# A cross-attention, tree-attention and expert kernel: the loop over tiles written out, tree mixing in four quarters of the array, other orders on all engines

**Profiler page.** How to read it: one execution, slowest core, us unless ns; L and a number is a source line. 1 busy time by engine, 2 the same in 40 slices (tenths; PEclk the granted TensorE clock), 3 DMA queues, 4 the chain that set the end, 5 groups by cost and what they waited for, 6 DMA issues and landing times.

```text
span 1200.9 us, 34872 instructions
## 1 busy us (share of the span) xinstructions
PE 1054.7 (88%) x11656; PEld 814.2 (68%) x11656; DVE 884.6 (74%) x2929; ACT 960.6 (80%) x2220; POOL 824.3 (69%) x871
## 2 busy tenths in 40 slices
PE   3788999999999999899998999989998999999864
PEld 2566777767677777676767777767776777777632
DVE  3237888887787878777876887768886787888763
ACT  2459888888988888689886888978886988888652
POOL 0136777787877777678775687857766877776755
PEclk9799999999999999999998999999999999999866
DMA  5000000000000000000000000000000000000000
GB/s 138 17 13 3 12 13 16 15 15 15 16 15 11 6 15 15 17 15 15 14 4 14 15 15 15 15 4 15 15 15 16 15 15 10 8 15 19 1 3 5
DMA packets 36588, 18.98 MB, mean 16 GB/s; under 512 B 13520, under 2 KB 36144, under 8 KB 36400
## 3 DMA queue, kind: packets, MB, share of 16 engines
q1 hardware_dynamic: 36400, 16.58, 5.2%
HBM read 14.47 MB, written 2.10 MB: 14 GB/s over the span
## 4 chain that ended last, share of the span: by engine, by line
PE 52%; DVE 18%; issue 14%; POOL 7%; ACT 6%; SPq 1%; POOLq 1%; DMA 0%; DVEq 0%; ACTq 0%
PE psXT L379 10%; PE psF L542 7%; PE psXT L453 5%; PE psF L564 5%; PE psXT L361 5%; POOL feat L1028 5%; DVE cand L914 4%; PE psXT L427 3%; DVE best L909 3%; DVE best L919 3%; PE psXT L440 3%; PE psXT L343 2%; DVE path L850 2%; PE psXT L280 1%; ACT xn L639 1%
## 5 line engine op out<-in xcount | busy, mean ns | idle before, releaser
L1044 POOL TENSOR_TENSOR wsum<-wsum,mw 128x1024 f32<-128x1024 f32 x192 | 452.3, 2356 | 9.1 <-DVE mw L943 5.9
L943 DVE SCALAR_TENSOR_TENSOR mw<-psF,cut,ew 128x1024 f32<-128x1024 f32 x256 | 324.9, 1279 | 81.8 <-ACT ew L743 80.1
L743 ACT ACTIVATE ew<-psF,lnz 128x1024 f32<-128x1024 f32 x256 | 287.2, 1123 | 23.8 <-PE psF L542 21.1
L658 ACT ACTIVATE p<-psXT,negmax 128x128 f32<-128x128 f32 x512 | 180.7, 371 | 4.9 <-DVE negmax L816 4.5
L542 PE MATMUL psF<-sel,usT 128*128 128x512 f16 x512 | 158.5, 393 | 25.5 <-DVE gT L954 15.3
L995 POOL TENSOR_TENSOR p<-p,rrow 128x512 f32<-128x512 f32 x128 | 130.2, 1036 | 15.7 <-DVE rrow L825 15.7
L379 PE MATMUL psXT<-pT,c 128*96 128x512 f32 x256 | 139.1, 626 | 0.8 <-ACT pT L572 0.8
L343 PE MATMUL psXT<-cT,q 96*128 96x128 f32 x1024 | 135.1, 282 | 2.5 <-ACT p L658 2.3
L343 PEld LDWEIGHTS psXT<-cT,q 96*128 96x128 f32 x1024 | 126.9, 198 | 3.3 <-ACT p L658 2.7
L1044 POOL TENSOR_TENSOR wsum<-mw 128x1024 f32<-128x1024 f32 x32 | 75.2, 2350 | 76.6 <-DVE mw L943 76.6
L394 PE MATMUL psXT<-vo,uT 96*128 96x128 f32 x1024 | 121.2, 277 | 0.0
(11 more groups left out here) (136 smaller groups left out, 2425.7 us busy)
## 6 DMA issues: line engine op xcount, KB each, us to landing
c<-c_dram SPq DMA_DIRECT2D x32, 96.0 KB, 2.1
cT<-cT_dram SPq DMA_DIRECT2D x32, 96.0 KB, 2.0
x<-x_dram SPq DMA_DIRECT2D x32, 64.0 KB, 2.0
xr<-x_dram SPq DMA_DIRECT2D x32, 64.0 KB, 2.1
y_dram<-y SPq DMA_DIRECT2D x32, 64.0 KB, 1.8
wqT<-wqT_dram SPq DMA_DIRECT2D x1, 512.0 KB, 4.2
wo<-wo_dram SPq DMA_DIRECT2D x1, 512.0 KB, 6.3
wdT<-wdT_dram SPq DMA_DIRECT2D x1, 512.0 KB, 4.1
```

The source lines that it names most:

```text
L658: ins = act.activation(p[:, k, i, :], bank[BANK[f"x.s{k}"]][:, i * M:i * M + M], ACT.Exp, bias=negmax[:, k, i:i + 1], accum_out=rowsum[:, ...
L743: done(f"e.x{h}", act.activation(ew[:, h % NEW, :], bank[BANK[f"e.s{h}"]], ACT.Exp, bias=lnz[:, ph, h:h + 1]))
L943: done(f"e.w{h}", dve.scalar_tensor_tensor(out=mw[:, h % NMW, :], in0=bank[BANK[f"e.s{h}"]], scalar=cut[:, ph, h:h + 1], in1=ew[:, h % NEW ...
L1044: done(f"e.a{h}", pool.tensor_tensor(wsum[:, ph % 2, :], mw[:, 0, :] if h == 1 else wsum[:, ph % 2, :], mw[:, h % NMW, :], ALU.add))
```

**Old kernel.**

| What | Value |
|---|---|
| time, median of 3 | 1200.16 us |
| the profiled execution: time, span | 1202.73 us, 1200.9 us |
| busy over the span: PE, ACT, DVE, POOL | 1054.7, 960.6, 884.6, 824.3 us (88, 80, 74, 69%) |
| busy from 100 to 240 us: PE, ACT, DVE, POOL | 128.89, 124.64, 112.85, 106.48 us of 140 |
| mean granted clock of TensorE | 0.953 |
| instructions | 34872 |
| PE's longest idle sums, by what ended them | xn from ACT 27.8 us (31 times), feat from POOL 23.9 (32), gT from DVE 15.3 (30), xnT from DVE 14.4 (32), issue 12.9 (4) |

**Reference program.**

```python
x = x + xattn(layernorm(x), ctx)   # 16 heads of 64: softmax(q k^T / 8) v, then Wo and bo
x = x + tree(layernorm(x))
x = x + experts(layernorm(x))      # 8 heads: best 10 of 32 x 32 pairs of keys, softmax over them,
                                   # sum of gelu(x . W_down[e]) * score * W_up[e]

def tree(x):                       # 16 heads of 8, 5 levels, causal over 64 positions
    paths = sigmoid(x @ Wp + bp)
    agree = pq * pk + (1 - pq) * (1 - pk)
    sim = cumprod(agree, -1).sum(-1) / 5
    attn = softmax(where(causal, -inf, sim))
    return (attn @ (x @ Wv)) @ Wo
```

**Modification.** All 38 turns (39 by the new lags) are written out by one function for all engines, so the loop, its registers and the phase `ph` are gone; `t` is always a number. The tree's mixing sends the heads of odd number to the other half of the output's partitions, which uses all four quarters of the array, and into two banks. What follows takes that up: the division reads two banks, the copy of the transposed result is made in two parts, the second with the two batch entries exchanged, and awo is loaded in 16 transfers of 8 rows in place of one of 128. The five orders, the lags and the buffers of BANK are others, and with them the extra waits of the steps that share a buffer.

```diff
-            for i in range(first):
-                turn(i, i, i)
-            with eng.Fori(first, NT, TURNS) as i:
-                for j in range(TURNS):
-                    turn(i + j, j, None)
-            for i in range(NT, NT + depth):
-                turn(i, i, i)
+            for i in range(NT + depth):
+                for name, lag in order.items():
+                    if 0 <= i - lag < NT:
+                        steps[name](i - lag)
...
-                   (awo, a["awo"]), (rootc, a["rootc"]), (cneg, a["cneg"]),
+                   *((awo[N * r + AD * c:N * r + AD * c + AD, :], a["awo"][AD * (2 * c + r):AD * (2 * c + r) + AD, :])
+                     for r in range(2) for c in range(AHP)), (rootc, a["rootc"]), (cneg, a["cneg"]),
...
-                for h in range(AH):
-                    for b in range(2):
-                        rows = slice(N * b, N * b + N)
-                        mm = pe.matmul(bank[BANK["t.mix"]][rows, h * 9:h * 9 + 9], am[rows, h % 2, h // 2, :],
-                                       v[rows, h, :], start=True, stop=True, tile_position=(N * b, N * b))
+                for c in range(AHP):
+                    for r in range(2):
+                        for b in range(2):
+                            h, to = 2 * c + r, b ^ r
+                            mm = pe.matmul(t01[N * to:N * to + N, r * 512 + c * 9:r * 512 + c * 9 + 9],
+                                           am[N * b:N * b + N, r, c, :], v[N * b:N * b + N, h, :],
+                                           start=True, stop=True, tile_position=(N * b, N * to))
...
-                done("t.csb", act.activation(actxT[:], bank[BANK["t.cturn"]][:, 0:128], ACT.Copy))
+                act.activation(actxT[0:N, :], bank[BANK["t.cturn"]][0:N, 0:128], ACT.Copy)
+                done("t.csb", act.activation(actxT[N:128, :].rearrange("d (b q) -> d b q", b=2),
+                                             bank[BANK["t.cturn"]][N:128, 0:128].rearrange("d (b q) -> d b q", b=2)[:, ::-1, :],
+                                             ACT.Copy))
...
-                m = bank[BANK["t.mix"]][:, 0:AH * 9].rearrange("q (h d) -> q h d", h=AH)
+                m = t01.rearrange("q (r x) -> q r x", r=2)[:, :, 0:AHP * 9].rearrange("q r (c d) -> q r c d", c=AHP)
...
 PE_ORDER = {
-    "x.q3": 2, "t.pv": 3, "x.s0": 2, "e.wturn": 5, "x.s3": 2, "x.s1": 2, "e.s1": 4, "t.fturn": 3, "e.out": 5,
-    "x.s2": 2, "e.s2": 4, "t.sim": 3, "x.p3": 2, "e.s3": 4, "e.s4": 4, "x.p1": 2, "t.mix": 3, "y.m1": 2,
-    "t.cturn": 3, "e.s5": 4, "x.p2": 2, "t.out": 3, "e.s6": 4, "y.m3": 2, "x.p0": 2, "y.m2": 2, "e.s7": 4,
-    "k.turn": 3, "y.m0": 2, "k.key": 3, "e.hid": 3, "y.out": 2, "x.turn": 1, "k.kturn": 3, "x.q1": 1, "e.s0": 3,
-    "x.q0": 1, "x.q2": 1, "t.turn": 2,
+    "e.s1": 5, "x.s3": 3, "e.s0": 5, "t.fturn": 4, "x.s1": 3, "e.s3": 5, "t.sim": 4, "e.wturn": 6, "e.s4": 5,
+    "x.p0": 3, "t.mix": 4, "e.s5": 5, "x.p2": 3, "t.cturn": 4, "y.m0": 3, "t.out": 4, "x.p3": 3, "y.m2": 3,
+    "x.p1": 3, "e.s7": 5, "y.m3": 3, "k.turn": 4, "y.m1": 3, "x.turn": 2, "k.key": 4, "e.hid": 4, "y.out": 3,
+    "e.s6": 5, "x.q1": 2, "x.q0": 2, "k.kturn": 4, "x.q2": 2, "e.out": 6, "x.s2": 2, "t.turn": 3, "t.pv": 3,
+    "e.s2": 4, "x.s0": 2, "x.q3": 2,
 }
 ACT_ORDER = {
-    "t.sb": 3, "x.w2": 2, "k.eb": 4, "t.pexp": 3, "t.v": 3, "k.lnz": 4, "e.x0": 4, "x.e0": 2, "e.x1": 4, "x.e3":
-    2, "t.fsb": 3, "x.e1": 2, "e.x2": 4, "x.e2": 2, "t.exp": 3, "e.x3": 4, "x.t1": 2, "e.x4": 4, "x.t3": 2,
-    "y.u1": 2, "t.csb": 3, "e.x5": 4, "x.t2": 2, "e.x6": 4, "x.t0": 2, "k.norm": 3, "k.high": 3, "e.x7": 4,
-    "y.u2": 2, "y.u3": 2, "y.u0": 2, "e.gelu": 3, "x.norm": 1, "k.shift": 3, "x.high": 1, "k.ksb": 3, "x.w1": 1,
-    "t.norm": 2, "x.w0": 1,
+    "e.x1": 5, "x.e0": 3, "e.x0": 5, "t.fsb": 4, "e.x3": 5, "x.e3": 3, "t.exp": 4, "x.e1": 3, "x.t0": 3, "e.x4":
+    5, "t.csb": 4, "x.t2": 3, "y.u0": 3, "e.x5": 5, "x.t3": 3, "x.t1": 3, "k.norm": 4, "y.u2": 3, "k.high": 4,
+    "y.u3": 3, "y.u1": 3, "e.x7": 5, "x.high": 2, "e.gelu": 4, "k.shift": 4, "x.norm": 1, "x.w1": 2, "k.ksb": 4,
+    "x.w0": 2, "e.x6": 5, "t.norm": 3, "x.w2": 2, "t.sb": 3, "k.eb": 4, "t.v": 3, "k.lnz": 4, "t.pexp": 3,
+    "e.x2": 4, "x.e2": 2,
 }
 DVE_ORDER = {
-    "k.z": 4, "t.path": 3, "x.x0": 2, "e.gate": 5, "x.x3": 2, "e.w0": 4, "e.w1": 4, "x.x1": 2, "x.r0": 2,
-    "x.r3": 2, "x.x2": 2, "x.r1": 2, "e.add": 5, "e.w2": 4, "x.r2": 2, "e.w3": 4, "t.div": 3, "e.w4": 4,
-    "t.res": 3, "e.w5": 4, "e.w6": 4, "k.low": 3, "x.stats": 1, "k.top": 3, "k.split": 3, "e.w7": 4, "y.res": 2,
-    "x.low": 1, "k.cand": 3, "x.w3": 1,
+    "x.x0": 3, "x.w3": 3, "e.w2": 5, "e.w1": 5, "x.x3": 3, "x.r0": 3, "e.w0": 5, "x.x1": 3, "e.w3": 5, "x.r3":
+    3, "x.r2": 3, "e.gate": 6, "x.stats": 1, "x.r1": 3, "t.div": 4, "e.w4": 5, "t.res": 4, "e.w5": 5, "k.low":
+    4, "k.top": 4, "x.low": 2, "k.split": 4, "e.w7": 5, "y.res": 3, "k.cand": 4, "e.w6": 5, "k.z": 4, "e.add":
+    6, "x.x2": 2, "t.path": 3,
 }
 POOL_ORDER = {
-    "t.feat": 3, "e.a1": 4, "x.n3": 2, "x.n1": 2, "x.n0": 2, "e.a2": 4, "x.n2": 2, "e.a3": 4, "k.root": 3,
-    "e.a4": 4, "e.a5": 4, "x.root": 1, "k.inner": 3, "e.a6": 4, "t.root": 2, "e.a7": 4,
+    "t.feat": 4, "e.a7": 6, "x.n0": 3, "e.a1": 5, "x.n2": 3, "x.n3": 3, "e.a2": 5, "x.n1": 3, "k.root": 4,
+    "e.a3": 5, "e.a4": 5, "e.a5": 5, "x.root": 1, "k.inner": 4, "t.root": 3, "e.a6": 5,
 }
 SP_ORDER = {
-    "ld.x": 0, "ld.xr": 2, "ld.ct": 1, "st.y": 6, "ld.c": 0,
+    "ld.x": 0, "st.y": 7, "ld.ct": 2, "ld.c": 2, "ld.xr": 2,
 }
 
 
 BANK = {
-    "x.q3": "x1", "t.pv": "t0", "x.s0": "t1", "e.wturn": "f0", "x.s3": "x0", "x.s1": "x1", "e.s1": "f0",
-    "e.out": "f1", "x.s2": "x0", "e.s2": "f0", "x.p3": "x1", "e.s3": "f1", "e.s4": "f0", "x.p1": "x0", "t.mix":
-    "t0", "y.m1": "t1", "t.cturn": "t0", "e.s5": "f1", "x.p2": "x1", "t.out": "t1", "e.s6": "f0", "y.m3": "x0",
-    "x.p0": "x1", "y.m2": "t1", "e.s7": "f1", "k.turn": "t0", "y.m0": "x1", "k.key": "t0", "e.hid": "f0",
-    "y.out": "x0", "x.turn": "x1", "k.kturn": "t1", "x.q1": "x0", "e.s0": "f1", "x.q0": "x1", "x.q2": "x0",
-    "t.turn": "t0",
+    "e.s1": "f1", "x.s3": "x0", "e.s0": "f0", "x.s1": "x1", "e.s3": "f1", "e.wturn": "f0", "e.s4": "f1", "x.p0":
+    "x0", "e.s5": "f0", "x.p2": "x1", "t.cturn": "t1", "y.m0": "x0", "t.out": "t0", "x.p3": "t1", "y.m2": "x1",
+    "x.p1": "x0", "e.s7": "f1", "y.m3": "t1", "k.turn": "t0", "y.m1": "x0", "x.turn": "x1", "k.key": "t0",
+    "e.hid": "f0", "y.out": "t1", "e.s6": "f0", "x.q1": "x1", "x.q0": "x0", "k.kturn": "t1", "x.q2": "x1",
+    "e.out": "f1", "x.s2": "x0", "t.turn": "t1", "t.pv": "t0", "e.s2": "f0", "x.s0": "x1", "x.q3": "t1",
 }
```

More of the change, by code:

```diff
@@ L147, in build, with run @@
         depth = max(lag for order in (PE_ORDER, ACT_ORDER, DVE_ORDER, POOL_ORDER, SP_ORDER) for lag in order.values())
-        first = -(-(depth + 4) // TURNS) * TURNS
-        def run(eng, steps, order):
+        def run(steps, order):
             assert set(order) == set(steps), set(order) ^ set(steps)
-            def turn(i, phase, tiles):
+            for i in range(NT + depth):
                 for name, lag in order.items():
-                    if tiles is None or 0 <= tiles - lag < NT:
-                        steps[name](i - lag, (phase - lag) % TURNS)
-            for i in range(first):
-                turn(i, i, i)
-            with eng.Fori(first, NT, TURNS) as i:
-                for j in range(TURNS):
-                    turn(i + j, j, None)
-            for i in range(NT, NT + depth):
-                turn(i, i, i)
+                    if 0 <= i - lag < NT:
+                        steps[name](i - lag)
         def after(eng, name, t):
-            if not isinstance(t, int) or 0 <= t < NT:
+            if 0 <= t < NT:
                 eng.wait_ge(s[name], 16 * (t + 1) if name in SP_ORDER else t + 1)
@@ L175, in at_ends @@
         def at_ends(eng, name, t):
-            if isinstance(t, int) and t < NT:
+            if t < depth or t >= NT - depth:
                 after(eng, name, t)
@@ L241, in _ @@
                     .then_inc(own["wqk_load" if i < 2 else "wload"], 16)
[L242 to L245, removed]
+            run(steps, SP_ORDER)
             sp.wait_ge(s["st.y"], 16 * NT)
@@ L284, in _, with x_turn, step @@
             steps = {}
[L286 to L292, removed]
+            def x_turn(t):
+                after(pe, "y.u2", t - 1)
+                at_ends(pe, "y.u2", t - 2)
+                at_ends(pe, "y.u2", t - 3)
+                at_ends(pe, "y.u2", t - 4)
+                at_ends(pe, "y.u2", t - 5)
+                at_ends(pe, "y.u2", t - 6)
                 pe.wait_ge(s["x.norm"], t + 1)
-                done("x.turn", pe.transpose(bank[BANK["x.turn"]][:, 0:128], xn[:, ph % 2, :], ident[:]))
+                done("x.turn", pe.transpose(bank[BANK["x.turn"]][:, 0:128], xn[:, t % 2, :], ident[:]))
             steps["x.turn"] = x_turn
             def queries(k):
-                def step(t, ph):
```

(153 more changed lines are left out.)

173 lines of the change are left out of this document (86 added, 87 removed).

**Predicted.** The prediction took TensorE, busy 92%, to bound the steady turn. From 1200 us it took 27 (loop), 28 (mixing) and 22 (idle time), and added 7 (awo transfers) and 5 (ends): 1135 us, range 1102 to 1172.

**After the run.** Change in run time: -4.8%.

The kernel after takes 1145.96 us (median of 4, 1142.8 to 1146.53) against 1201.7 us beside it: a ratio of 0.9524, 95% interval 0.948 to 0.9568. The prediction was 1135 us, range 1102 to 1172.

A forecast was written before the change was run, and what follows sets the result against it.

The forecast's parts named there:

- The loop: Jumps back of the loop over the turns: writing the turns out removes them, 27 us taken of 29 counted.
- The mixing: Tree mixing on TensorE's own path: four quarters bring it near the similarity's cost, about 0.9 us a turn, 28 us.
- The idle time of TensorE: TensorE's idle 2.7 us a turn: turning the normalised tile a turn later saves 0.7 us a turn, 22 us.
- The start: Loading ahead of the start: 15 added awo transfers, each 0.43 us on the issuing queue, cost 7 us.
- The ends: First and last tiles: a tile passes through about one more partial turn, costing 5 us.
- The slower ending: New orders and bank exchanges: waits of 2.5 us or more a turn, 80 us, giving 1237 us; slower had chance 0.07.

**Why the total was right and two of its terms were not.**

The kernel became 56 us faster for three causes, which runs that change one part at a time separate. The largest is the loop: writing the 38 turns out, alone, took the kernel from 1202 to 1178 us, 24 us. The new orders, lags and buffers, with the old mixing and with awo loaded in 16 transfers, took it to 1156 us, 22 us. The mixing in four quarters took it to 1146 us, 10 us.

**The loop: right.** Predicted were 27 us for four jumps back. Written out alone the kernel gained 24 us: a turn with a jump back took 38.8 to 41.0 us instead of 33.5, with idle time on TensorE that no wait explains, 12.9 us in the four, and without the loop most turns take 33.5 us.

**The mixing: the step that failed.** The prediction said that TensorE bounds the turn, that 64 pieces in four quarters would cost what the similarity's 64 pieces cost, and that the 0.9 us saved a turn lie on TensorE's own path, 28 us in all. The middle part held: 2.04 us a tile became 1.12. The last did not. With the old mixing put back into the new kernel the turn is 32.73 us, with the new one 32.42, and the time differs by 10 us (1156.2 against 1146.0). The next chain was that close: in VectorE's queue the residual behind the mixing stands after a mask, a step that waits for ScalarE's exponential. The mask starts 12.7 us after the turn's reciprocal on VectorE with either mixing; with the shorter one VectorE waits 0.83 us a turn for the exponential, where it had waited 0.62 and 0.20 us for TensorE, and the residual comes 0.30 us earlier, which is the turn's gain. The chain that ended last reaches the residual over TensorE's mixing when that is long, and over the exponential and the mask when it is short. In the old orders, with half of the mixing left out, the kernel gained 7 to 9 us; there the division stood behind such a mask from the start, and TensorE came to wait for the division. A busy share of 92% was read as a bound, while the chain over ScalarE and VectorE was only some 0.3 us a turn shorter.

**The idle time of TensorE: right in size, in part by luck.** Predicted were 22 us from the new orders, 0.7 us a turn, because the normalised tile is turned a turn after it is made. Between the old orders, written out, and the new orders with the old mixing the 31 turns went from 1040.5 to 1019.0 us, 21.6 us, and the steady turn from 33.49 to 32.73. Only half of that is idle time: in seven turns it fell from 14.8 to 12.2 us, and TensorE's busy time from 219.7 to 217.0 us with the same matmuls; why the busy time fell is not settled. TensorE's waits for the normalised tile and its halves, 7.6 us in seven turns, are gone as forecast, but waits for the softmax, 4.3, and for the tree's input, 3.2, came in and take up as much. What fell on balance is the wait for GpSimd's features, from 4.7 to 2.1 us, which the prediction did not name. Moving only the normalising ahead of the GELU made the kernel 71 us slower, as it then waited for GpSimd, so what that one move is worth is not shown.

**The start: right in kind, a little less in the trace.** Predicted were 7 us for 15 more transfers of 0.43 us each. With awo loaded at once the kernel took 1138.5 us, 7.5 less, and the first reciprocal came 5.2 us earlier: a piece of 4 KB took the issuing queue 0.29 to 0.38 us, not 0.43.

**The ends: wrong.** Predicted were 5 us more for the longer way of a tile. What lies outside the 31 turns came to 135.0 us with the old orders and to 131.5 us with the new kernel and awo loaded at once, one trace each: 3.5 us less, though the lags go one turn further.

The sum came within 11 us in part by luck, as the misses offset each other: the mixing gave 18 us less than forecast and the loop 3 less, while by the traces the ends cost some 8 less and the start some 2 less.

The slower ending that was named, new waits of 2.5 us a turn from orders that do not fit, did not come in the changed kernel. It is real all the same: the new mixing in the old orders took 1234.6 us, since the second bank made TensorE wait 1.6 us a turn.

**What to carry to other kernels.**

With five engines in step, a cut on the busiest engine is worth no more than the distance to the next chain; here 0.92 us off TensorE gave 0.31 us a turn. Before counting such a cut in full, look at who uses the result and what stands ahead of it in that engine's queue. Look for idle time at the jumps back of a loop of long turns; here four of them cost 24 us. Two banks for the mixing, or one step moved in one queue, made this kernel slower (1234.6 and 1249.3 us) while the other orders stayed as they were: such a change has to be tried together with the orders of all engines.

**What the runs showed of the hardware.**

- A jump back of the loop of four turns left TensorE 3.5 us, VectorE 2.4 us and ScalarE 2.3 us without work or a wait that the profile shows; at the other three jumps TensorE stood 3.0 to 3.3 us. The granted clock then was 0.70 on average for the next 8.9 us, so part of the time ran at 1.2 in place of 2.4 GHz.
- Waits of 2.8 us a turn on TensorE came with a lower clock too, in the run with the normalising moved: a mean granted clock of 0.95 over seven turns, where the undisturbed turns of the other orders show 1.00.
- 64 small matmuls (64x64 weights, 9 columns) took 2.04 us on two quarters and 1.12 us on four: 32 and 17.5 ns a piece.
- A transfer of 4 KB took the issuing queue 0.29 to 0.38 us, most larger ones 0.43; 16 of 4 KB in place of one of 64 KB let the last weight's transfer start 5.0 us later.
